# Node stage: scale and shift as fused VectorE passes, the two exponentials together, logits three slices later

**Profile.** How to read it: one execution, slowest core, us unless ns; L and a number is a source line. 1 busy time by engine, 2 the same in 40 slices (tenths; PEclk the granted TensorE clock), 3 DMA queues, 4 the chain that set the end, 5 groups by cost and what they waited for, 6 DMA issues and landing times. The chain is left out here.

```text
span 4390.0 us, 91710 instructions
## 1 busy us (share of the span) xinstructions
PE 4059.4 (92%) x28004; PEld 3403.2 (78%) x28005; DVE 2633.0 (60%) x7401; ACT 1766.4 (40%) x3482; POOL 2396.0 (55%) x2075
## 2 busy tenths in 40 slices
PE   7849999999999999999999999498888849999998
PEld 3338888888888888888888888355555539999998
DVE  8936666666666666666666666477787721111111
ACT  1114444444444444444444444144444423333333
POOL 5647777777777777777777777144444421111111
PEclk9969999999999999999999999788999979999999
DMA  8844444444444444444444444322222211111110
GB/s 255 286 135 114 108 111 111 110 108 110 110 110 109 110 111 109 108 110 110 110 109 110 111 109 106 88 83 97 84 71 87 68 46 35 36 36 36 36 35 28
DMA packets 336740, 434.39 MB, mean 99 GB/s; under 512 B 102410, under 2 KB 278819, under 8 KB 336525
## 3 DMA queue, kind: packets, MB, share of 16 engines
q0 software_dynamic: 86256, 241.09, 20.7%
q1 hardware_dynamic: 250429, 192.65, 14.7%
HBM read 334.03 MB, written 102.39 MB: 99 GB/s over the span
## 5 line engine op out<-in xcount | busy, mean ns | idle before, releaser
L303 POOL DMA_INDIRECT xl<-xl_d,idx x1584 | 1798.0, 1135 | 663.0 <-issue 452.0
L455 ACT ACTIVATE s<-psz 128x512 f32<-128x512 f32 x792 | 473.6, 598 | 1132.7 <-PE psz L524 1132.7
L542 PE MATMUL psa<-px,hot 128*128 128x264 f32 x3168 | 837.3, 401 | 5.2 <-DVE px L430 5.2
L535 PEld LDWEIGHTS pss<-att_sb,s 128*128 128x128 f32 x6336 | 773.5, 193 | 11.7 <-ACT s L455 1.1
L535 PE MATMUL pss<-att_sb,s 128*128 128x8 f32 x6336 | 764.1, 247 | 0.7 <-ACT s L455 0.7
L542 PEld LDWEIGHTS psa<-px,hot 128*128 128x128 f32 x3168 | 563.1, 191 | 74.9 <-DVE px L430 5.3
L522 PE MATMUL psz<-hotT,xrp 128*128 128x512 f32 x1584 | 584.1, 450 | 28.8 <-ACT hotT L446 15.8
L524 PEld LDWEIGHTS psz<-ident,xl 128*128 128x128 f32 x3168 | 396.8, 141 | 109.5 <-issue 1.6
L524 PE MATMUL psz<-ident,xl 128*128 128x128 f32 x3168 | 477.7, 273 | 0.0
L1342 POOL DMA_INDIRECT out_dram<-x_res,x_node x105 | 102.3, 974 | 678.3 <-DVE x_res L1364 678.3
L430 DVE TENSOR_TENSOR px<-xl,px 128x1536 f32<-128x1536 f32 x264 | 451.3, 1750 | 1.3 <-ACT px L480 1.3
(11 more groups left out here) (233 smaller groups left out, 5280.3 us busy)
## 6 DMA issues: line engine op xcount, KB each, us to landing
xl<-xl_d,idx POOLq DMA_INDIRECT x1584, 2.9
st<-st_d SPq DMA_DIRECT2D x132, 136.0 KB, 2.2
st_d<-new SPq DMA_DIRECT2D x132, 136.0 KB, 2.5
xrw<-xr_d SPq DMA_DIRECT2D x132, 132.0 KB
x_row<-routed_d SPq DMA_DIRECT2D x105, 130.0 KB, 2.1
n_st<-st_d SPq DMA_DIRECT2D x25, 544.0 KB, 4.1
xl_d<-lr SPq DMA_DIRECT2D x25, 528.0 KB, 3.0
xr_d<-lr SPq DMA_DIRECT2D x25, 528.0 KB, 4.2
```

The costliest lines, as they stand in the source:

```text
L303: pool.indirect_dma_start(xl[:, r, j, :], None, xl_d[:, :], bass.IndirectOffsetOnAxis(idx[:, r, j:j + 1], 0), bounds_check=NODES - 1, oob_ ...
L455: act.activation(s[:, h, 512 * g:512 * g + 512], psz[:, h, :], ACT.Relu, scale=0.8).then_inc(s_made, 1)
L535: last = pe.matmul(ps_e[:, HEADS * j:HEADS * j + HEADS], s[:, h, P * j:P * j + P], att_sb[:, h, :], start=h == 0, stop=h == 1)
L542: last = pe.matmul(psa[:, 0:HEADS * HS], hot[:, qc, j, :].bitcast(F32), px[:, qc, j, :, :].rearrange("p h f -> p (h f)"), start=j == 0, st ...
```

**Timings so far.**

| what | value |
|---|---|
| time, median of 3 | 4390.81 us (4389.82 to 4392.09) |
| the profiled execution: its own time, its span | 4391.79 us, 4390.0 us |
| granted TensorE clock, mean over the span | 0.961 |
| node stage: the 25 copies of x2T (L1191) begin | 2841.0 to 3533.2 us, so 28.84 us a slot |
| granted TensorE clock in 60 us windows of the node stage, from 3000 to 3540 | 0.89 to 0.91 |
| busy in 3300 to 3360 us (60 us) | PE 52.28, DVE 46.66, ACT 26.32, POOL 26.55 us |
| table loads of ScalarE, 1283 ns each, in 3150 to 3700 us | L1197 27, L1185 15, L1181 13 |

**Reference program.**

```python
y = out.reshape(N, 256) + bias
z = y + x                                            # x here: the normalized input
zn = (z - mean(z)) * rsqrt(var(z) + 1e-5) * gamma + beta
x1 = x_in + elu(zn)                                  # residual
x2 = layernorm(x1)
H = gelu(x2 @ W1 + b1)                               # 256 -> 1024
probs = softmax(H @ Wg + bg)                         # 8 experts
assign = argmax(probs)                               # out = x1 + probs[assign] * (H @ Wd[assign] + bd[assign])
```

**Patch.** GpSimd's two passes `scale_shift` go. VectorE does them in two fused passes per tile, (y - mean) * gamma and then * rstd + beta, so that the first needs no rstd; `neg` moves behind them. The softmax's shift of the logits becomes a function of its own ahead of `node_middle`; `node_end` (second residual pass and its moments) comes ahead of `place`, and what follows the second rstd becomes `node_normal`, last. ScalarE does three Gelus, then both exponentials, then five Gelus. TensorE computes logits three slices behind the first layer, ranks after six slices instead of four, and the turn ahead of the last two logits.

```diff
--- before.py
+++ after.py
@@ -828,7 +828,7 @@
         sb = lambda n, s, d=F32: ctx.enter_context(nc.sbuf_tensor(n, s, d))
         ps = lambda n, s, d=F32: ctx.enter_context(nc.psum_tensor(n, s, d))
         sem = lambda n: ctx.enter_context(nc.semaphore(n))
-        stb = sb("n_st", [P, RING, T4, SW]); xnb = sb("n_xn", [P, RING, T4, D]); xb = sb("n_x", [P, RING, T4, D]); znorm = sb("znorm", [P, T4, D]); scaled = sb("scaled", [P, T4, D])
+        stb = sb("n_st", [P, RING, T4, SW]); xnb = sb("n_xn", [P, RING, T4, D]); xb = sb("n_x", [P, RING, T4, D]); scaled = sb("scaled", [P, T4, D])
         rden = sb("rden", [P, T4, HEADS]); z = sb("z", [P, T4, D]); y = sb("n_y", [P, T4, D]); neg = sb("neg", [P, T4, D]); eneg = sb("eneg", [P, T4, D])
         stats = sb("n_stats", [P, T4, 6]); mv = sb("n_mv", [P, T4, 2]); ve = sb("n_ve", [P, T4]); rstd = sb("n_rstd", [P, T4])
         row = sb("row", [P, RING, T4, RW]); x2n = sb("x2n", [P, T4, D]); x2T = sb("x2T", [P, 2, GROUP]); H = sb("H", [P, HC, GROUP])
@@ -843,7 +843,7 @@
         pad = sb("pad", [P, RW]); padpos = sb("padpos", [P, EXPERTS], I32)
         psx = ps("psx", [P, 2, GROUP]); psh = ps("psh", [P, 4, GROUP]); psl_ = ps("psl", [P, 512]); psr_ = ps("psr", [P, 512])
         psl = psl_[:, 0:T4 * EXPERTS].rearrange("p (t e) -> p t e", e=EXPERTS); psr = psr_[:, 0:(T4 + 1) * EXPERTS].rearrange("p (t e) -> p t e", e=EXPERTS)
-        cz = sem("n_cz"); consts = sem("n_consts"); wload = sem("n_wload"); loaded = [sem(f"n_loaded{q}") for q in range(RING)]; xnb_done = sem("xnb_done"); zn_done = sem("zn_done"); scaled_done = sem("scaled_done"); shifted = sem("shifted")
+        cz = sem("n_cz"); consts = sem("n_consts"); wload = sem("n_wload"); loaded = [sem(f"n_loaded{q}") for q in range(RING)]; xnb_done = sem("xnb_done"); scaled_done = sem("scaled_done"); shifted = sem("shifted")
         x1_done = sem("x1_done"); z_done = sem("z_done"); ve_made = sem("n_ve_made"); rstd_made = sem("n_rstd_made"); neg_done = sem("neg_done"); eneg_done = sem("eneg_done"); x2_done = sem("x2_done")
         xT = sem("n_xT"); xT_copied = sem("xT_copied"); h_made = sem("h_made"); gelu_done = sem("gelu_done"); l_part = sem("l_part"); lm_done = sem("lm_done"); ex_done = sem("ex_done")
         hot_done = sem("n_hot_done"); r_made = sem("r_made"); pos_done = sem("pos_done"); scattered = [sem(f"scattered{q}") for q in range(RING)];
@@ -948,24 +948,16 @@
                 pool.wait_ge(loaded[b], 48 * (u + 1))
                 pool.tensor_tensor(xnb[:, b, :, :], xnb[:, b, :, :], bias_r[:].unsqueeze(1).to_broadcast([P, T4, D]), ALU.add).then_inc(xnb_done, 1)
 
-            def scale_shift(g):
-                pool.wait_ge(zn_done, g + 1)
-                pool.tensor_tensor(scaled[:], znorm[:], gamma_r[:].unsqueeze(1).to_broadcast([P, T4, D]), ALU.mult).then_inc(scaled_done, 1)
-                pool.wait_ge(scaled_done, g + 1)
-                pool.tensor_tensor(z[:], scaled[:], beta_r[:].unsqueeze(1).to_broadcast([P, T4, D]), ALU.add).then_inc(shifted, 1)
-
             def first():
                 pool.wait_ge(wload, 7 * 16)
                 add_node_bias(0, 0, 0)
                 rsqrt(0, 0)
-                scale_shift(0)
                 rsqrt(0, 1)
 
             def slot(g, b, u, hidden=True, ahead=True, route=True):
                 if ahead:
                     add_node_bias(g + 1, *after(b, u))
                     rsqrt(g + 1, 0)
-                    scale_shift(g + 1)
                 if route:
                     scatter(g - 1, previous(b, u)[0])
                 if ahead:
@@ -1036,15 +1028,18 @@
                 if logits:
                     lg_step(g - 2)
                 moments(g, y, 0)
+                for t in range(T4):
+                    ins = dve.scalar_tensor_tensor(out=scaled[:, t, :], in0=y[:, t, :], scalar=mv[:, t, 0:1], in1=gamma_r[:], op0=ALU.subtract, op1=ALU.mult)
+                ins.then_inc(scaled_done, 1)
+                dve.wait_ge(scaled_done, g + 1)
                 dve.wait_ge(rstd_made, 2 * g + 1)
                 for t in range(T4):
-                    ins = dve.tensor_scalar(znorm[:, t, :], y[:, t, :], mv[:, t, 0:1], rstd[:, t:t + 1], ALU.subtract, ALU.mult)
-                ins.then_inc(zn_done, 1)
-
-            def node_middle(g, b, u):
-
+                    ins = dve.scalar_tensor_tensor(out=z[:, t, :], in0=scaled[:, t, :], scalar=rstd[:, t:t + 1], in1=beta_r[:], op0=ALU.mult, op1=ALU.add)
+                ins.then_inc(shifted, 1)
                 dve.wait_ge(shifted, g + 1)
                 dve.tensor_scalar(neg[:], z[:], 0.0, None, ALU.min).then_inc(neg_done, 1)
+
+            def node_middle(g, b, u):
                 if not (isinstance(u, int) and u == 0):
                     dve.wait_ge(scattered[b], 16 * T4 * u)
                 dve.scalar_tensor_tensor(out=row[:, b, :, 0:D], in0=z[:], scalar=0.0, in1=xb[:, b, :, :], op0=ALU.max, op1=ALU.add).then_inc(link_s, 1)
@@ -1055,6 +1050,8 @@
                 dve.scalar_tensor_tensor(out=row[:, b, :, 0:D], in0=eneg[:], scalar=-1.0, in1=row[:, b, :, 0:D], op0=ALU.add, op1=ALU.add).then_inc(x1_done, 1)
                 dve.wait_ge(x1_done, g + 1)
                 moments(g, row[:, b, :, 0:D], 1)
+
+            def node_normal(g, b, u):
                 dve.wait_ge(rstd_made, 2 * g + 2)
                 dve.tensor_copy(row[:, b, :, D], mv[:, :, 0])
                 dve.tensor_copy(row[:, b, :, D + 1], rstd[:]).then_inc(link_s, 1)
@@ -1066,13 +1063,17 @@
                 ins.then_inc(x2_done, 1)
 
             RT = 9
+            def shift_logits(g):
+                dve.wait_ge(lg_done, g + 1)
+                dve.tensor_reduce(lmax[:], lg[:], AX.X, ALU.max).then_inc(route_s, 1)
+                dve.wait_ge(route_s, RT * g + 1)
+                dve.tensor_tensor(lg[:], lg[:], lmax[:].unsqueeze(2).to_broadcast([P, T4, EXPERTS]), ALU.subtract).then_inc(lm_done, 1)
+
             def choose(g, b, last=False):
 
                 then, n = chain(route_s, g, RT)
+                n[0] = 1
                 e3 = lambda v: v.unsqueeze(2).to_broadcast([P, T4, EXPERTS])
-                dve.wait_ge(lg_done, g + 1)
-                then(dve.tensor_reduce(lmax[:], lg[:], AX.X, ALU.max))
-                dve.tensor_tensor(lg[:], lg[:], e3(lmax[:]), ALU.subtract).then_inc(lm_done, 1)
                 dve.wait_ge(ex_done, g + 1)
                 then(dve.tensor_reduce(lmax[:], ex[:], AX.X, ALU.add))
                 then(dve.reciprocal(lmax[:], lmax[:]))
@@ -1118,6 +1119,7 @@
                 node_start(0, 0, 0, False)
                 node_middle(0, 0, 0)
                 node_end(0, 0, 0)
+                node_normal(0, 0, 0)
 
             def slot(g, b, u, hidden=True, ahead=True, route=True):
                 nb, nu = after(b, u)
@@ -1132,13 +1134,17 @@
                 elif route:
                     lg_step(g - 1)
                 if route:
-                    choose(g - 1, pb, last)
+                    shift_logits(g - 1)
                 if ahead:
                     node_middle(g + 1, nb, nu)
                 if route:
+                    choose(g - 1, pb, last)
+                if ahead:
+                    node_end(g + 1, nb, nu)
+                if route:
                     place(g - 1, pb, last)
                 if ahead:
-                    node_end(g + 1, nb, nu)
+                    node_normal(g + 1, nb, nu)
             slots(dve, first, slot)
 
             q = [0]
@@ -1202,17 +1208,14 @@
 
             def slot(g, b, u, hidden=True, ahead=True, route=True):
                 if hidden:
-                    gelu(g, 0)
-                    gelu(g, 1)
+                    for c in range(3):
+                        gelu(g, c)
                 if route:
                     softmax(g - 1)
-                if hidden:
-                    for c in range(2, 4):
-                        gelu(g, c)
                 if ahead:
                     elu(g + 1)
                 if hidden:
-                    for c in range(4, HC):
+                    for c in range(3, HC):
                         gelu(g, c)
                 if ahead:
                     copy_turned(g + 1)
@@ -1262,18 +1265,21 @@
             def slot(g, b, u, hidden=True, ahead=True, route=True):
                 if hidden:
                     pe.wait_ge(xT_copied, g + 1)
-                    up(g, 0)
-                    for c in range(1, 4):
+                    for c in range(3):
                         up(g, c)
-                        logits(g, c - 1)
+                    for c in range(3, 6):
+                        up(g, c)
+                        logits(g, c - 3)
                 if route:
                     ranks(g - 1)
                 if hidden:
-                    for c in range(4, HC):
+                    for c in range(6, HC):
                         up(g, c)
-                        if c == HC - 1 and ahead:
-                            turn(g + 1)
-                        logits(g, c - 1)
```

(5 more changed lines are left out.)

**Effect.** Slower: a run takes 1.8% more time than it did.

The changed kernel takes 4474.73 us, median of 4 runs (4473.5 to 4479.77); the kernel before took 4391.15 us beside it. The ratio is 1.0175, with a 95% interval of 1.0135 to 1.0216: slower by 83.6 us.

A forecast was written before the change was run, and what follows sets the result against it. It took TensorE to decide: idle over 5 us before the turn, then at low clock, it delays ranks, exponentials and the loop. About 3.6 us a slot, 24 times 3.6 = 87 us, gave 4478 us, within 4400 to 4525.

The forecast's parts named there:

- the low clock: TensorE, node stage: after idling over 5 us before the turn it starts slow, so turn, last logits and first layer run slow.
- The loop: End of each node-stage slot: posi, four scatters, second rstd, copy and normalize take 11.1 us; the change leaves POOL's order.
- VectorE's own sum: VectorE ahead of posi: time freed against longer passes and the earlier residual pass puts posi 0 to 0.6 us later.
- two small instructions: VectorE's lg (2.06 us) and pr (1.49), against 0.19 for like ones: without POOL's company some 3.2 us go.
- a wait: VectorE ahead of posi: its wait for rstd, about 1.1 us, goes.
- a product of the first slot: TensorE's first layer, given as evidence of the low clock: 2.07 us at 2842.08, the same 1.10 only from 2849.41.
- three logits more of work: TensorE: ranks come behind this added work, at about 16.5 us of the slot even at full clock.
- late ranks and late exponentials: Behind TensorE's low clock, ranks and both exponentials come 2 to 4 us later, and the loop with them.
- a slip of 2 to 4: Delay in us of ranks and both exponentials, and the loop with them, behind TensorE's slow turn, last logits and first layer.

**Why the prediction was right.**

**The main cause.** The change made the kernel slower (4474.7 us against 4391.2) because it gathered TensorE's waiting into one gap of 5.8 us ahead of the transposes of the next group, and the low clock that follows (granted 0.77 to 0.84 over the stage, 0.89 to 0.91 before) falls on the work that the rest of the slot hangs on: transposes, last logits and the first slices of the first layer. VectorE then waits 1.25 us a slot for the logits and 1.85 us for the softmax exponential, 2.8 us more than before, of the 3.56 us by which a slot grew. Filling the gap with seven useless products, and nothing else, took the changed kernel to 4425.8 us, so some 49 of the 84 us hang on the low clock.

**A second cause of about the same size.** The positions, and with them the scatters, come later, because the second residual pass and its moments now stand ahead of them. With the positions computed ahead of that pass again, and the ranks one slice earlier, the changed kernel took 4423.6 us, 51 us less. The two shares overlap: the longer loop also makes the gap longer, 5.8 us against 3.4, and no run took away both.

**The loop was read rightly.** The prediction said that the slot is closed by a loop: positions, four scatters on GpSimd, only behind them the second reciprocal root, then the copy and the normalized rows. From positions to rows it measured 11.1 us before and 10.8 after. With the root made ahead of the scatters the changed kernel took 4312.0 us, and the gap ahead of the transposes was gone with the loop.

**VectorE's own sum was near.** The prediction took off 3.2 us for two small instructions freed of GpSimd's company and 1.1 us for a wait, and added two fused passes of about 1.5 us for one of 1.4, and 3.4 us for the second residual pass with its moments. It called the sum 0 to 0.6 us; its own terms add up to 0.7. Two terms were off: the small instructions took 2.34 and 1.69 us in the steady slots and fell to 0.19 each, 3.65 us in all, and a fused pass over four tiles takes 1.67. With these the sum is 0.6 us. With the gap filled a slot is 1.55 us longer than before. Of that 0.33 and 0.15 are what is left of the waits for the logits and the exponential, and 0.43 is a stop at the loop's turn that the prediction did not have. That leaves about 0.6, or 0.4 if one allows for the profiled execution being 6.7 us longer than the median.

**The low clock was read rightly, its path only in part.** The prediction had TensorE idle over 5 us ahead of the transposes, because behind the ranks it has 6.2 us of work left and the loop needs 12. That held: 6.1 and 11.8 us, and a gap of 5.8. It had the low clock behind the gap, and the transposes took 1.97 us instead of 1.09. Its evidence was weaker than it seemed: it pointed to a product of the first slot that took 2.07 us, but in that slot TensorE had stood idle for 48 us ahead of the transposes just before, which tells nothing of 5 us:

```profile
2839.04 1.94 PE L1232 MATMUL psx<-n_ident,x2n 128*128 128x128 f32 x8 [48.28 <-DVE x2n L1065]
```

It also put the ranks behind three logits more of work; by the code it is two slices of the first layer more, with three logits ahead of the ranks in both kernels. And it let the loop slip by late ranks and late exponentials. The softmax exponential was late, 1.85 us, and so was the sum of the logits, 1.25 us. The ranks cost VectorE no wait: it reaches them at 3304.07 us, straight from its own moments, and TensorE had begun the last rank product at 3303.54.

**The size was in part luck.** 3.6 us a slot were forecast and 3.56 came. But the prediction worked out only 0 to 0.6 us and a slip of 2 to 4, not the 3.6 (24 times that are 86 us, not its 87). It counted on the ranks, which cost nothing, and left out the stop at the loop's turn, 0.4 us. That it agrees so closely is chance; the direction and the range follow from its mechanism.

**Why the kernel before didn't pay.** Its granted clock was below 1 as well, 0.89 to 0.91. But its TensorE waited in the middle of the slot, 1.4 us for a Gelu and 1.2 us for the one-hots, and the slow work behind that was later slices, for which nothing in the loop waited: VectorE waited 0.04 us a slot for the logits and 0.29 for the exponential. This is read from the waits; no run kept the clock of the kernel before high.

**The same happens to half of the change.** The fused passes alone, all orders kept, were expected to gain and took 4422.7 us beside 4393.8 before. Shorter work on VectorE ended TensorE's wait in the middle, and 3.1 us gathered ahead of the transposes. With four useless products there they took 4350.5 us, 43 us less than the kernel before. So the passes are no cost.

**A page beside it.** The Trainium skill, "TensorE: Matmul & The Clock Gate", Part 1, says that a gate halves TensorE's clock from 2.4 to 1.2 GHz when the engine has been idle, and gives it back when it works again; the trace agrees, with 1.97 us behind the gap against 1.09 us without it for the same eight transposes.

**What to carry to other kernels.**

A wait of TensorE isn't only its own length: ask which instructions will run at the low clock behind it, and whether the slot's loop hangs on them. A change that frees another engine can move such a wait from a harmless place to a costly one; filling it with products of no use is a cheap test of that, and here it was worth 49 us in the changed kernel and 72 with the fused passes alone. Before shortening work on a loop, look on each engine's queue for an item that stands behind something it doesn't need: putting the root ahead of the scatters was worth 163 us in the changed kernel, the gap that went with it included.

**What was not expected of the hardware.**

With the fused passes VectorE stops at the turn of its loop, once in three slots, where the kernel before never did. The profile puts no releaser to it ("issue"):

```profile
3119.46 0.19 DVE L1022 TENSOR_SCALAR rden<-n_st 128x32 f32<-128x32 f32 x1 [1.65 <-issue]
```

It is 1.6 to 1.8 us in the changed kernel and with the passes alone, and 4.1 to 4.5 us with the root ahead of the scatters. In each of these the page of the profile counts 61 packets on one queue for instructions, against 31 in the kernel before; the line of after:

```profile
q14 instruction: 61, 0.50, 0.0%
```

The Trainium skill, "Runtime: NRT & Kernel Launch", Instruction fetch mechanics, says that a taken branch whose target is no longer held forces the engine to fetch it before it goes on. The doubled packets agree with that, but no run here changed the length of VectorE's loop alone, so the cause is argued and not shown. The stop takes 0.4 us a slot of the 3.56 (six stops, 10.0 us, in 24 slots).
